# Filtered messages of a graph layer: one multiply of eight tiles, or four of two tiles with an add behind each

## What is computed around the change

The change lies in the second layer's aggregation over 103,125 edges. The edges of the reference are sorted by `dst`; the kernel computes the filters ahead of this stage and leaves them in memory, sorted by source node, in `slots_by_src`.

## Time and profile before

| what | us |
|---|---|
| median of three runs (lowest to highest) | 6208.82 (6206.86 to 6218.83) |
| the profiled execution, its own time / its span | 6199.59 / 6197.5 |
| first multiply of the stage starts / last starts (107 of them) | 3306.2 / 4541.1, so 11.65 for a turn |
| `pay_s` load, issue to landing, median | 4.9 |
| DVE idle in front of the multiply for a gather's DMA, between 3320 and 4520 us | 98.5 |
| busy from 3800 to 4200 us (400 us): PE / DVE / POOL | 292.60 / 343.47 / 311.74 |

### The profile page before, as it was taken

How to read it: one execution, slowest core, us unless ns; L and a number is a source line. 1 busy time by engine, 2 the same in 40 slices (tenths; PEclk the granted TensorE clock), 3 DMA queues, 4 the chain that set the end, 5 groups by cost and what they waited for, 6 DMA issues and landing times.

```text
span 6197.5 us, 82380 instructions
## 1 busy us (share of the span) xinstructions
PE 4764.3 (77%) x22989; PEld 3322.4 (54%) x22989; DVE 4570.0 (74%) x5500; ACT 2173.9 (35%) x3980; POOL 3413.6 (55%) x3116
## 2 busy tenths in 40 slices
PE   5859999989999333777765777777778999955548
PEld 3438888878888232333334666666664555451213
DVE  8986775459999698999996888888864000169796
ACT  4644433335553333555541222222224000133233
POOL 2777777777777777899945777777710000000000
PEclk9559999999999555999987887887888999958777
DMA  8918954469997999422326666666641444037573
GB/s 223 250 26 237 287 173 136 138 223 306 308 307 252 334 329 302 153 86 71 88 81 218 219 217 214 219 216 220 214 89 38 150 154 151 16 102 225 174 229 124
DMA packets 696172, 1161.91 MB, mean 187 GB/s; under 512 B 268249, under 2 KB 483780, under 8 KB 681893
## 3 DMA queue, kind: packets, MB, share of 16 engines
q1 hardware_dynamic: 329563, 539.70, 30.0%
q0 software_dynamic: 134656, 328.87, 17.1%
q10 hardware_dynamic: 231626, 289.16, 13.9%
HBM read 672.47 MB, written 484.93 MB: 187 GB/s over the span
## 4 chain that ended last, share of the span: by engine, by line
PE 43%; DVE 33%; issue 10%; DMA 6%; POOL 4%; ACT 1%; SPq 1%; DVEq 0%; ACTq 0%; POOLq 0%
PE psall L1562 11%; PE psall L1595 10%; PE psall L1747 9%; DVE arena L2321 7%; DVE arena L2331 7%; DVE arena L2292 6%; DMA arena<-table_x,arena 5%; POOL arena L1014 4%; PE psall L1680 4%; DVE arena L2385 3%; DVE arena L2548 3%; PE psall L1551 1%; PE psall L1518 1%; DVE arena L1982 1%; PE psall L1711 1%
## 5 line engine op out<-in xcount | busy, mean ns | idle before, releaser
L1003 POOL DMA_INDIRECT slots_by_src<-arena,pos_s x806 | 1346.8, 1671 | 254.9 <-issue 235.7
L1014 POOL DMA_INDIRECT arena<-table_x,arena x856 | 957.6, 1119 | 407.3 <-issue 241.0
L1657 PE MATMUL psall<-arena 128*65 128x313 f32 (+1 forms) x2800 | 866.7, 452 | 263.4 <-DVE arena L2331 263.4
L981 POOL DMA_INDIRECT slots_by_block_pair<-arena x806 | 841.2, 1044 | 377.4 <-issue 216.4
L1680 PE MATMUL psall<-arena 128*125 128x256 f32 x1712 | 580.5, 513 | 343.3 <-DVE arena L2385 343.3
L1179 ACT ACTIVATE arena<-psall 128x500 f32<-128x500 f32 (+3 forms) x668 | 306.1, 465 | 1368.4 <-PE psall L1692 1043.3
L1657 PEld LDWEIGHTS psall<-arena 128*65 128x65 f32 (+1 forms) x2800 | 337.2, 130 | 791.9 <-DVE arena L2331 407.0
L1562 PE MATMUL psall<-shared_w,arena 128*128 128x256 f32 x3264 | 752.1, 384 | 2.2 <-DVE arena L2224 2.2
L1680 PEld LDWEIGHTS psall<-arena 128*125 128x125 f32 x1712 | 440.7, 264 | 459.8 <-DVE arena L2385 363.3
L1595 PE MATMUL psall<-arena 128*128 128x250 f32 x2880 | 626.9, 378 | 40.3 <-issue 20.0
L1562 PEld LDWEIGHTS psall<-shared_w,arena 128*128 128x128 f32 x3264 | 607.4, 191 | 76.6 <-DVE arena L2224 2.5
(11 more groups left out here) (337 smaller groups left out, 7006.3 us busy)
## 6 DMA issues: line engine op xcount, KB each, us to landing
arena<-slots_by_src SPq DMA_DIRECT2D x107, 1040.0 KB, 4.9
filters<-arena ACTq DMA_DIRECT2D x204, 520.0 KB
arena<-filters POOLq DMA_DIRECT2D x202, 520.0 KB, 6.0
slots_by_src<-shared_on SPq DMA_DIRECT2D x15, 4680.0 KB
weights_out<-arena ACTq DMA_DIRECT2D x125, 320.0 KB, 3.0
arena<-counts SPq DMA_DIRECT2D x50, 781.5 KB, 4.3
counts<-arena ACTq DMA_DIRECT2D x125, 312.5 KB
weights_in<-arena ACTq DMA_DIRECT2D x125, 312.5 KB
```

The source lines that it names most:

```text
L981: G.indirect_dma_start(slots_c, bass.IndirectOffsetOnAxis(ap=pos_c[:, j, q:q + 1], axis=0), rec_c[:, c, :], None).then_inc(s["scattered_c" ...
L1003: G.indirect_dma_start(slots_s, bass.IndirectOffsetOnAxis(ap=pos_s[:, c:c + 1], axis=0), ring_s[:, g % SLOTS, c % TG, :], None).then_inc(r ...
L1014: G.indirect_dma_start(hg[:, f % 2, j, :], None, t_x1, bass.IndirectOffsetOnAxis(ap=pay_s[:, f % 2, j, S_IDX:S_IDX + 1].bitcast(I32), axis ...
L1657: last = MM(ps[gat_bank(n, wn, h_, c)][0:F + 1, 0:z - a], rows, g["e1"][:, q % g["RE"], a:z], start=(b == 0), stop=(b == NT - 1))
```

```diff
@@ def edge_load(f):
-                    sp.wait_ge(s["e_msg"], f - 1)
+                    sp.wait_ge(s["e_msg"], F_G * (f - 1))
@@ def edge_sums(f):
-                pe.wait_ge(s["e_msg"], f + 1)
                 for g in range(F_G):
                     n = F_G * f + g
+                    pe.wait_ge(s["e_msg"], n + 1)
@@
-            def messages(f):
-                dve.wait_ge(feat_in[f % 2], 16 * F_T * (f // 2 + 1))
-                V.tensor_tensor(hg[:, f % 2, :, :], hg[:, f % 2, :, :], pay_s[:, f % 2, :, 0:D], ALU.mult)\
+            def message(f, g):
+                if g == 0:
+                    dve.wait_ge(feat_in[f % 2], 16 * F_T * (f // 2 + 1))
+                cut = slice(TS_G * g, TS_G * (g + 1))
+                V.tensor_tensor(hg[:, f % 2, cut, :], hg[:, f % 2, cut, :], pay_s[:, f % 2, cut, 0:D], ALU.mult)\
                     .then_inc(s["e_msg"], 1)
 
-            def adds(f):
-                _, blocks = nc.values_load_multi_w_load_instructions(bkt_s[0:1, F_G * f:F_G * (f + 1)],
-                                                                     [mybir.EngineType.DVE])
-                for g in range(F_G):
-                    n = F_G * f + g
-                    if g % 2 == 0:
-                        dve.wait_ge(s["e_sum"], n + 2)
-                    if n:
-                        dve.wait_ge(s["e_add"], n)
-                    a = flat(r0[:, bass.ds((blocks[g] & 31).with_bounds(min_val=0, max_val=NT - 1), 1), :])
-                    V.tensor_tensor(a, a, sums_at(n), ALU.add).then_inc(s["e_add"], 1)
+            def blocks_of(f):
+                return nc.values_load_multi_w_load_instructions(bkt_s[0:1, F_G * f:F_G * (f + 1)],
+                                                                [mybir.EngineType.DVE])[1]
+
+            def add(f, g, blocks):
+                n = F_G * f + g
+                if g % 2 == 0:
+                    dve.wait_ge(s["e_sum"], n + 2)
+                if n:
+                    dve.wait_ge(s["e_add"], n)
+                a = flat(r0[:, bass.ds((blocks[g] & 31).with_bounds(min_val=0, max_val=NT - 1), 1), :])
+                V.tensor_tensor(a, a, sums_at(n), ALU.add).then_inc(s["e_add"], 1)
@@ for i in range(max(W_STEPS, F_STEPS + AHEAD + 1)):
                 f = i - AHEAD
-                if 0 <= f < F_STEPS:
-                    messages(f)
-                if 0 <= f - 1 < F_STEPS:
-                    adds(f - 1)
+                blocks = blocks_of(f - 1) if 0 <= f - 1 < F_STEPS else None
+                for g in range(F_G):
+                    if 0 <= f < F_STEPS:
+                        message(f, g)
+                    if blocks:
+                        add(f - 1, g, blocks)
```

## The result

The changed kernel takes 6175.8 us, median of four runs (6169.71 to 6180.92), against 6207.89 us: a ratio of 0.9949, 95% interval 0.9937 to 0.9962, or 32 us less. The profiled execution took 6174.94 us, its span is 6173.0 us.

The account below looks back on a forecast made before the run. GpSimd's gather issue was taken as the bound; shrinking the gathers' hold to 0.5 us a turn saves 0.9 x 107 = about 95 us, giving 6115 us, between 6075 and 6185.

Parts of the forecast that it names:

- GpSimd's gather issue bounds the turn: Aggregation turn: eight undisturbed GpSimd gathers cost 10.0 us of 11.65 us, and most of the rest is their stretch.
- The multiply holds a gather near its start until it ends: Gathers beside VectorE's multiply: those starting inside it end 0.83 us after its end; stretch 1.38 us a turn.
- Why the hold shrank: Multiply cut in four: hold ends with its piece, held gather mostly finds a gap; 0.5 us a turn remains.
- I expect it to land just in time: Filter load behind the fourth piece: piece ends some 1.7 us later, load takes 4.9 us, yet lands in time.
- The rival named in the forecast: Gathers beside the multiply: hold proportional to multiplied time, 1.67 us a turn, 31 us more, about 6240 us; slower 0.08.
- VectorE and TensorE: Pieces cost VectorE 0.48 us more but fill 0.66 us a turn between dependent adds; TensorE starts its sums earlier.

## Why the prediction was right on the hold and wrong on the load

**The outcome.** The forecast was 6115 us, some 94 us less; the measured time is 6175.8 us, 32 us less (ratio 0.9949, interval 0.9937 to 0.9962). The direction held, and the size was a third. The main cause: cutting the multiply freed GpSimd's gathers by 0.92 us a turn, and 0.58 us of that went into a new wait of GpSimd for the load of filters and indices, which now waits for the last of the four pieces. With 0.05 us more of other idle time that leaves 0.29 us a turn, 31 us over 107 turns. With a third buffer for that load, and nothing else changed, the kernel took 6103.76 us (ratio 0.9837).

**GpSimd's gather issue bounds the turn: right where the load is in time.** With the third buffer the changed kernel's turn was 10.77 us: eight gathers at 0.953 us with 0.303 us between them (10.05 us), 0.42 us of hold, and 0.29 us of other idle time. VectorE waited for gathered rows in the same kernel, 104 us between 3320 and 4480 us.

**The multiply holds a gather near its start until it ends: right, and by the size forecast.** In the kernel before, each of the 105 stretched gathers past the first two turns ended 0.826 us, within 0.02, after a multiply's end. Gathers beside the adds and the one-hots took their 0.95 us. The Trainium skill (SBUF — State Buffer, "Who interferes with whom") says that a VectorE instruction with two SBUF inputs contends with a GpSimd instruction that reads SBUF, while one with at most one SBUF input, outside the two-port modes, does not. The traces agree: the multiply, beside which gathers were held until it ended, has both inputs in SBUF, where the gather's indices lie too, and the instructions beside which gathers kept 0.95 us have one input in PSUM. The forecast left 0.5 us of hold a turn and saved 0.9; measured are 0.43 and 0.92, which over 107 turns is 98 us.

**Why the hold shrank: half right.** The forecast had a hold end with its piece, which is right, and a held gather then mostly find the gap that an add makes. In the changed kernel none of the 147 held gathers was followed by a held one. But the gaps were not needed: with the four pieces back to back and the adds behind them, 74 gathers were held and not 147, each to the end of one piece, and the hold was 0.17 us a turn, less than the 0.43 with adds between. That kernel was the faster one: 6136.21 us (ratio 0.989 against 0.9949). Its gain is the shorter hold, not an earlier load: GpSimd waited 0.62 us a turn for the load against 0.58.

**"I expect it to land just in time": the step that failed.** The forecast saw that the fourth piece ends later than the multiply did (it put this at 1.7 us; the load was issued 1.2 us later) and that the load takes 4.9 us, and never worked out when GpSimd would ask for it. It put the wait for the load at nothing; measured are 0.58 us a turn. The load of a turn is released in the turn two ahead of it, so two turns are the sum of: multiply's start to the load's issue, the issue to the first gather, the first gather to the last, and the last gather's start to the multiply. Before, that is 2.37 + 7.33 + 10.3 + 3.18 = 23.2 us, two turns of 11.6; the 7.33 us stood against a load of about 5, so 2.3 us were spare. At the turn that GpSimd can reach, 10.77 us, the changed kernel would leave 2 x 10.77 - 3.57 - 9.4 - 3.94 = 4.6 us for the load, less than any turn that waited for it showed: 5.0 us at the least, 5.24 in the median, 8.22 at the most. Against the kernel before, the issue comes 1.2 us later, two shorter turns take 1.6 us, and the last gather's start to the multiply 0.8 us more; the shorter run of gathers gives 0.9 us back. The same cost shows alone: the kernel before, with its one multiply kept and only the load released behind the adds, was 1.22% slower, with 0.68 us of new wait in a turn 0.73 us longer.

**The rival named in the forecast**, that the hold stays proportional to the multiplied time, did not occur: multiplied time rose from 2.29 to 2.74 us a turn, and the hold fell to a third.

**VectorE and TensorE: right.** The pieces cost 0.45 us more a turn than one multiply; 0.48 was forecast, where the forecast's own line through two sizes gives 0.46. The adds' waits for each other went from 67.6 us to nothing. In the changed kernel GpSimd's waits for TensorE added up to 27.1 us, none above the usual 0.30 between two gathers. Neither engine set the turn.

**What stays open.** The third buffer in the kernel before gave 0.14% (interval 0.04 to 0.24%) with no shorter turn. In the profiled executions the stage's 6 us come from the last turn, where GpSimd waited 10.10 us for its load without the buffer and 0.79 us for TensorE with it; why that one load came so late was not looked for. Why the time from the last gather to the multiply grew (3.18 to 3.94, and 4.64 us with the third buffer) was not tried; with the third buffer it was longest and that kernel the fastest.

## What to carry to other kernels

An instruction cut into pieces also moves the signal behind its last piece: list what is released there (here a load into a double buffer), and check its slack at the turn that is hoped for, not at the turn before, since a faster consumer asks earlier. Where two changes relieve the two ends of one loop, each alone can look small: here 0.5% and 0.14%, together 1.6%. And before interleaving work to open gaps for a blocked engine, try the pieces back to back: the end of each was gap enough here, with two pieces (1.21 us) about as long as the blocked engine's own step (1.256 us).

## What the runs showed of the hardware that was not expected

- A held gather gets in between two VectorE instructions that follow each other without a gap: with four pieces in 2.50 us the eight gathers of a turn lost 0.17 us, with one multiply in 2.29 us they lost 1.35. All 74 stretched gathers ended 0.82 to 0.84 us after the end of a piece behind which the next was already running.
- In the traces of all six kernels that were run GpSimd stands still once in every 14 turns (112 gathers), 1.3 to 5.3 us beyond its usual 0.30, inside a turn and with no wait that the profile names. It is most of the idle time inside a turn, 0.16 us a turn in the kernel before and 0.29 in the changed kernel with a third buffer. Its cause was not looked for.
